# A one-layer language-model tower: the selective scan in two groups of two batches

**Profiler page.** One profiled execution on the slowest core, in us unless ns is written; L12 is line 12 of the kernel. 1 busy time (PEld: TensorE's weight loads), 2 busy tenths in 40 slices (PEclk: granted clock), 3 DMA queues, 4 the chain that ended last, 5 costly groups with the idle time before them and its releaser, 6 DMA issues.

```text
span 342.4 us, 5814 instructions
## 1 busy us (share of the span) xinstructions
PE 278.7 (81%) x1626; PEld 237.2 (69%) x1627; DVE 235.4 (69%) x643; ACT 167.4 (49%) x376; POOL 156.6 (46%) x168
## 2 busy tenths in 40 slices
PE   0869889882269998857999997999659989999982
PEld 0558668671166565656899896978559879999972
DVE  8789999999757967254157969687767554555550
ACT  1667697787325745647751525143314344444420
POOL 8349999999600062121021839350704714333332
PEclk9999999999568999989999999899969999999998
DMA  4493003000500000000001522022202542222110
GB/s 107 69 271 100 2 1 92 2 0 0 165 19 3 1 0 0 2 0 0 0 4 47 159 73 94 2 94 70 106 11 61 174 130 70 69 64 62 48 46 0
DMA packets 18297, 18.99 MB, mean 55 GB/s; under 512 B 5658, under 2 KB 15383, under 8 KB 18210
## 3 DMA queue, kind: packets, MB, share of 16 engines
q1 hardware_dynamic: 16338, 13.96, 15.6%
q0 software_dynamic: 1936, 4.76, 3.7%
HBM read 13.75 MB, written 6.04 MB: 58 GB/s over the span
## 4 chain that ended last, share of the span: by engine, by line
PE 33%; DVE 31%; issue 13%; POOL 10%; ACT 6%; DMA 3%; SPq 2%; DVEq 0%; POOLq 0%; ACTq 0%
PE ps L1399 28%; DVE acc L976 10%; POOL e L555 3%; PE ps L1672 2%; POOL sorted_rows L563 2%; DVE Av L1007 1%; POOL e L554 1%; DMA acc<-sorted_rows 1%; DVE BCz L1092 1%; DMA BCz<-in_L_ffn_W 1%; DVE stats L937 1%; DVE xch L1070 1%; POOL r L547 1%; ACT xB L759 1%; ACT acc L665 1%
## 5 line engine op out<-in xcount | busy, mean ns | idle before, releaser
L976 DVE SCALAR_TENSOR_TENSOR acc<-ps,convw,acc 128x511 f32<-128x511 f32 (+2 forms) x60 | 44.0, 746 | 2.2 <-ACT acc L665 0.7
L1399 PE MATMUL ps<-e,hidT 128*128 x228 | 38.5, 320 | 4.1 <-DVE cnt L1195 2.8
L1399 PE MATMUL ps<-e1r,rT 128*128 (+1 forms) x190 | 38.2, 348 | 2.1 <-DVE rT L1248 2.0
L1399 PEld LDWEIGHTS ps<-e,hidT 128*128 128x128 f32 x228 | 34.3, 197 | 5.0 <-issue 5.0
L1399 PEld LDWEIGHTS ps<-e1r,rT 128*128 128x128 f32 (+1 forms) x190 | 31.1, 193 | 7.3 <-issue 2.8
L1399 PE MATMUL ps<-m,xch 128*128 128x196 f32 x192 | 35.4, 343 | 0.7 <-ACT xch L831 0.7
L1399 PEld LDWEIGHTS ps<-m,xch 128*128 128x128 f32 x192 | 33.3, 198 | 1.3 <-ACT xch L831 1.1
L1399 PE MATMUL ps<-rT,m1r 128*128 128x512 f32 x120 | 29.2, 400 | 2.0 <-ACT BCz L736 2.0
L601 POOL DMA_INDIRECT out_h<-acc,ids x19 | 18.9, 996 | 25.6 <-DVE acc L1363 24.5
L1399 PE MATMUL ps<-uT,winr 128*128 128x512 f32 x100 | 27.7, 407 | 2.6 <-DVE uT L969 2.6
L831 ACT ACTIVATE xch<-ps 128x512 f32<-128x512 f32 x24 | 14.2, 596 | 31.8 <-PE ps L1399 31.8
(11 more groups left out here) (250 smaller groups left out, 673.0 us busy)
## 6 DMA issues: line engine op xcount, KB each, us to landing
BCz<-in_L_ffn_W SPq DMA_DIRECT2D x4, 576.0 KB, 4.2
acc<-sorted_rows SPq DMA_DIRECT2D x19, 98.0 KB, 2.1
acc<-sorted_rows SPq DMA_DIRECT2D x19, 96.0 KB, 2.0
stg<-in_L_ffn_W SPq DMA_DIRECT2D x4, 384.0 KB, 3.5
stg<-in_L_ffn_W SPq DMA_DIRECT2D x8, 192.0 KB, 4.0
sorted_rows<-sorted_rows SPq DMA_DIRECT2D x4, 194.0 KB
m<-in_L_attn_mlp_W SPq DMA_DIRECT2D x1, 576.0 KB, 5.5
stg<-in_L_attn_mlp_W SPq DMA_DIRECT2D x1, 384.0 KB, 5.2
```

Of the source, the lines that this page charges most:

```text
L976: ins = V.scalar_tensor_tensor(acc[:, n % 3, d:S], ps[:, n % 3, 0:S - d], convw[:, n % NCT, k:k + 1], acc[:, n % 3, d:S], ALU.mult, ALU.add)
L1399: return T.matmul(o, l, r, start=start, stop=stop)
```

**Old kernel.**

| | before |
|---|---|
| time, median of 3 | 343.44 us (342.67 to 343.56) |
| the profiled execution | 344.2 us, span 342.4 us |
| mean granted TensorE clock | 0.952 |
| TensorE busy | 278.7 us, 81% of the span |
| VectorE busy | 235.4 us, 69% |
| ScalarE busy | 167.4 us, 49% |
| GpSimd busy | 156.6 us, 46% |
| chain of waits, by engine | TensorE 33%, VectorE 31%, issue 13%, GpSimd 10%, ScalarE 6% |

**Reference program.**

```python
h = tok_embedding(token_ids)                       # 4 x 512 tokens, 192 wide, looked up by row and column
x = layernorm(h)
# Mamba-2 block, one head of 384 channels, state 128
z, xBC, dt = split(rmsnorm(x, norm1_w) @ in_proj_W)
dt  = softplus(dt + dt_bias)
xBC = silu(causal_conv1d(xBC, conv_w, 4 taps) + conv_b)      # 384 x, 128 B, 128 C channels
xs, B, C = split(xBC)
state = state * exp(dt_t * A) + dt_t * outer(x_t, B_t)       # over the 512 tokens of a batch
y_t   = state @ C_t + D * x_t
y = rmsnorm(y * silu(z), ssm_norm_w) @ out_proj_W
res = x + y
h = h + gelu(rmsnorm(res, norm2_w) @ mlp_W1) @ mlp_W2        # 192 -> 768 -> 192
# mixture of 4 experts, top 1
x2 = layernorm(h);  e = argmax(x2 @ Wg + bg)
out = h + gelu(x2 @ W1[e] + b1[e]) @ W2[e] + b2[e]
```

**Change tried.** The scan's unit is a chunk of one batch, and units go in the order of `unit(k)`: the four chunks of batches 0 and 1 in turn, then those of batches 2 and 3. Units 0 to 5 stand in the convolution's last six steps, 6 and 7 behind it. All z projections are done by step 13; softplus runs for each group, at steps 6 and 15. Decays are made by batch (four chunks at a time) and not by chunk, GpSimd preparing them. The first group's output projection, its normalization and the first six MLP tiles stand among units 8 to 15. The sum for the gate's mean moves from GpSimd to VectorE; the split of the MLP's first weight, and that of the experts' second weights, from GpSimd to ScalarE and VectorE. One staging buffer is left for the experts' first weights, in another order. The amount of matrix work is the same.

```diff
+def unit(k):
+    g, i = divmod(k, UNITS)          # UNITS = 8, PAIR = 2
+    c, p = divmod(i, PAIR)
+    return g, c, p
+def tile_of(k):
+    g, c, p = unit(k)
+    return (PAIR * g + p) * TB + c
...
+        Z_STEPS = {0: (0, 1), 1: (2, 3), 3: (4, 5), 4: (6, 7), 8: (8, 9), 9: (10, 11), 12: (12, 13), 13: (14, 15)}
+        TURN_STEPS = {1: 1, 6: 2, 10: 3}
+        XTOK_STEPS = {6: 0, 7: 1, 8: 2, 9: 3, 11: 4, 12: 5, 13: 6, 14: 7, 16: 8, 17: 9, 18: 10, 19: 11}
+        SCAN0 = 14
...
 # GpSimd
+            def segments(b):
...
+                for k in range(2):
+                    last = g.tensor_tensor(av[:, k], upto[:].to_broadcast([P, TB, P]),
+                                           per_token(decayr[:, k, w].bitcast(F32)).to_broadcast([P, TB, P]), ALU.mult)
+            def mask_decays(b):
+                e = ex[b // PAIR][:, 0, b % PAIR]
+                link(g.tensor_tensor(e, e, per_token(dt[:, b * TB:(b + 1) * TB]).to_broadcast([P, TB, P]), ALU.mult))
+                g.tensor_tensor(e, e, upto[:].to_broadcast([P, TB, P]), ALU.mult).then_inc(s["lm_ready"], 1)
...
+            dt_in(0)
...
+            dt_out(0)
+            segments(0)
+            segments(1)
...
+            for b in range(PAIR):
+                chunk_ends(b)
+                mask_decays(b)
+            scale_b(0, 0)
+            for b in range(PAIR):
+                scale_c(b)
+            dt_in(1)
+            scale_b(0, 1)
+            centre_gate()
+            dt_out(1)
+            segments(2)
+            gate_dots(0)
+            first_gates()
+            scale_b(0, 2)
+            gate_dots(1)
+            pow_gate(0)
+            gate_dots(2)
+            segments(3)
+            for b in range(PAIR, NB):
+                chunk_ends(b)
+            pow_gate(1)
+            scale_b(1, 0)
+            for b in range(PAIR, NB):
+                scale_c(b)
+            gate_dots(3)
+            scale_b(1, 1)
+            pow_res(0)
+            gate_dots(4)
+            scale_b(1, 2)
+            pow_res(1)
+            gate_dots(5)
+            pow_gate(2)
             split_expert(0)
+            pow_gate(3)
             split_expert(1)
-            pow_gate(0)
+            pow_res(2)
             split_expert(2)
...
                 pow_second(q)
                 if q:
                     scatter(q - 1)
-                if q < NE // 2:
-                    for e in (2 * q, 2 * q + 1):
-                        split_second(e)
 # ScalarE
+            act.wait_ge(s["ld_m1"], 6 * 16)
+            A.activation(m1r[:, 0, :], stg0[:, 0, :], ACT.Identity, scale=n2A[:, 0:1])
+            A.activation(m1r[:, 2, :], stg0[:, 1, :], ACT.Identity, scale=n2B[:, 0:1]).then_inc(s["m1_hi"], 1)
...
+            for n in range(NB * NCT):
+                tap(n)
+                if n == 6:
+                    softplus(0)
+                elif n == 10:
+                    decays(0)
+                    decays(1)
+                elif n == 15:
+                    softplus(1)
+                if n:
+                    silu(n - 1)
+                for m in Z_STEPS.get(n, ()):
+                    z_silu(m)
+                if n in TURN_STEPS:
+                    u_hi(TURN_STEPS[n])
+                k = n - SCAN0
+                if k >= 1:
+                    square(k - 1)
+                if k >= 2:
+                    keep_turned(k - 2)
+                if n in XTOK_STEPS:
+                    xtok(XTOK_STEPS[n])
...
+            silu(NB * NCT - 1)
+            decays(2)
...
+            decays(3)
...
 # VectorE
+            for step in range(NB * NCT):
+                conv(step)
...
+                k = step - SCAN0
+                if k == -1:
+                    mask(0)
+                if k >= 0:
+                    if k % 2:
+                        mask((k + 1) // 2)
+                    gate_and_state(k)
+                if k == NB:
+                    gate_factors(0)
+            m1_lo()
...
+            gate_and_state(6)
+            gate_and_state(7)
+            gate_factors(1)
+            mask_decays(2)
+            mask_decays(3)
+            residual(0, 0)
+            residual(0, 1)
+            mask(TB)
...
 # TensorE
+            for n in range(NB * NCT):
...
                 project_xbc(b, c)
+                for m in Z_STEPS.get(n, ()):
+                    pe.wait_ge(s["uT_split"], m // TB + 1)
+                    project_z(m // TB, m % TB)
+                if n == 9:
+                    seg(0)
+                if n == 10:
+                    seg(1)
+                if n in TURN_STEPS:
+                    if n == 10:
+                        pe.wait_ge(s["e_ready"], 1)
+                    turn_u(TURN_STEPS[n])
+                k = n - SCAN0
+                if k == -1:
+                    bc(0)
+                if k >= 0:
+                    scan(k)
+                if k >= 2:
+                    turn_gated(k - 2)
+                if n in XTOK_STEPS:
+                    xtok(XTOK_STEPS[n])
...
+            seg(2)
+            xtok(12)
+            scan(6)
+            turn_gated(4)
+            xtok(13)
+            seg(3)
+            scan(7)
...
+            for k in range(UNITS, 2 * UNITS):
+                scan(k)
+                if k < UNITS + 2:
+                    out_proj(1, 2 * (k - UNITS))
+                    out_proj(1, 2 * (k - UNITS) + 1)
+                else:
+                    turn_gated(k - 2)
+                if k == 11:
                     turn_res(0)
+                for n in {12: (0,), 13: (1, 2), 14: (3, 4), 15: (5,)}.get(k, ()):
+                    mlp_up(n)
```

More of the change, by code:

```diff
@@ L69 @@
 HG = D + NE
+PAIR = 2
+UNITS = PAIR * TB
+GROUPS = NB // PAIR
+E1_ORDER = (1, 2, 0, 3)
+def unit(k):
[5 more added lines that the diff above has]
+    return (PAIR * g + p) * TB + c
 def build(nc, a, out):
@@ L464, in _, with normalise @@
             g.memset(winr[KB:P, 3, :].bitcast(F32), 0.0).then_inc(s["win_zero"], 1)
[L465 to L471, removed]
+            g.memset(m1r[KB:P, 3, :].bitcast(F32), 0.0).then_inc(s["m1_zero"], 1)
+            pool.wait_ge(s["m1_zero"], 1)
+            def normalise(b):
                 pool.wait_ge(s["rstd_ready"], b + 1)
@@ L491, in _ @@
[L491 to L510, removed]
@@ L511, in _, with dt_in @@
-            link(g.tensor_tensor(wgb[:], wgb[:], wg_sum[:, 0:1, :].to_broadcast([P, D, NE]), ALU.subtract))
-            for c in range(HT):
+            for b in range(NB):
+                pool.wait_ge(s["var_ready"], b + 1)
+                g.tensor_tensor(rstd2[:, b], var2[:, b], mhalf[:, 0:2 * TB].rearrange("p (a t) -> p a t", a=2),
+                                ALU.pow).then_inc(s["rstd_ready"], 1)
+                if b:
+                    normalise(b)
+            def dt_in(gr):
+                w = slice(gr * UNITS, (gr + 1) * UNITS)
+                pool.wait_ge(s["ld_scal"], 48)
+                pool.wait_ge(s["z_copied"], (gr + 1) * UNITS)
+                link(g.tensor_scalar(dtx[:, w], dg[:, w, DTC], scal[:, 0:1], None, ALU.add))
+                link(g.tensor_scalar(dta[:, w], dtx[:, w], 0.0, 2.0, ALU.max, ALU.mult))
+                link(g.tensor_tensor(dta[:, w], dta[:, w], dtx[:, w], ALU.subtract))
+                g.tensor_scalar(dtx[:, w], dtx[:, w], 0.0, None, ALU.max).then_inc(s["dt_abs"], 1)
@@ new lines, in dt_out @@
+            def dt_out(gr):
+                w = slice(gr * UNITS, (gr + 1) * UNITS)
+                pool.wait_ge(s["dt_abs"], gr + 1)
+                pool.wait_ge(s["dt_exp"], gr + 1)
+                g.tensor_tensor(dt[:, w], dtx[:, w], dtl[:, w], ALU.add).then_inc(s["dt_ready"], 1)
+                pool.wait_ge(s["dt_ready"], gr + 1)
+                link(g.tensor_scalar(decay[:, w], dt[:, w], scal[:, 3:4], -1.0, ALU.mult, ALU.mult))
+                link(g.tensor_copy(decayr[:, 0, w], decay[:, w]))
+                link(g.tensor_tensor(decayr[:, 1, w], decay[:, w], decayr[:, 0, w].bitcast(F32), ALU.subtract))
@@ L722, in square, with decays @@
+            def decays(b):
+                for k, bank in enumerate(seg_banks(b)):
+                    act.wait_ge(s["seg_psum"], 2 * b + k + 1)
+                    last = A.activation(ex[b // PAIR][:, k, b % PAIR], ps[:, bank, :].rearrange("p (c t) -> p c t", t=P),
+                                        ACT.Exp)
+                last.then_inc(s["e_ready"], 1)
             def square(k):
-                c, b = divmod(k, NB)
-                m = b * TB + c
+                m = tile_of(k)
                 act.wait_ge(s["gated"], k + 1)
@@ L769, in square_res @@
                              ).then_inc(s["ssq2_done"], 1)
[L771 to L791 removed]
+            for n in range(NB * NCT):
[20 more added lines that the diff above has]
+                    xtok(XTOK_STEPS[n])
+                if n == NB * NCT - 2:
+                    first_norm_again(0)
+            xtok(12)
+            silu(NB * NCT - 1)
+            decays(2)
+            square(5)
+            keep_turned(4)
```

(254 more changed lines are left out.)

593 lines of the change are left out of this document (261 added, 332 removed).

**Predicted.** No one engine bounds 24 to 167.5 us; 109 us of TensorE work at 80% use takes 136, ending 7.5 us earlier. With 0.5 us added behind it: 343.4 - 7.0 = 336.4 us, range 325 to 348.

**Effect.** Run time went up by 3.7%.

| | before | after |
|---|---|---|
| time, median | 343.06 us (341.84 to 343.56) | 355.75 us (353.57 to 358.60) |
| ratio | | 1.0369, 95% interval 1.0294 to 1.0445 |
| the profiled execution | 344.2 us, span 342.4 us | 353.57 us, span 351.8 us |
| mean granted TensorE clock | 0.952 | 0.953 |
| TensorE busy | 278.7 us | 284.6 us |

The change is 12.7 us slower. Of these 9.4 us, 1.9 lie ahead of the convolution's first VectorE step (27.87 us before, 29.77 after), in a stretch in which other executions of both kernels differ as much.

The account below looks back on a forecast made before the run.

Parts of the forecast that it names:

- The other way that the forecast named: Convolution: ScalarE's and GpSimd's in-order queues hold back taps and masks; TensorE use 73%, up-projection ends at 173, kernel 349 us.
- TensorE's hole between 74 and 104 us: Wait for last convolutions, step size, decays and masks: 16.2 us TensorE idle, to be filled by first group's scan and projections.
- The five extra table loads: Convolution on ScalarE: softplus and decays there cost about five more table loads of 1.28 us each.
- the assumed TensorE use of 80%: From 24 us to the first up-projection's end: 109 / 0.8 = 136 us, ending at 160 instead of 167.5.
- 109 us of work in 136: Same stretch: 112.6 us of TensorE work, less 3.6 us at full clock, leaves 109, forecast to take 136 us.
- the 93% of the old scan: Kernel before, 104 to 145 us: TensorE paces the scan, busy 38.0 of 41 us; not expected after the change.
- 0.5 us: Behind the first up-projection: added because the second expert weights' split moves from GpSimd to ScalarE and VectorE.

**Why the prediction was wrong.**

The forecast was 336.4 us, 7 us faster, with a range up to 348; measured were 355.75 us, 12.7 us slower. The other way that the forecast named, at 349 us, lay just outside its range.

**The main cause.** ScalarE and TensorE work their streams in order, and the change put long work ahead of the convolution's next tap: pairs of z projections on TensorE and their silus on ScalarE, and eight table loads of 1.28 us on ScalarE, where the kernel before had three, at the convolution's end. VectorE, which had set the convolution's pace, waited 27.6 us for taps, against 0.7 us before. With the z pairs one channel tile later alone the kernel took 348.73 us, with the loads away alone 351.59, with both 340.74, less than the 344.4 us of the kernel before run beside them. Neither does it alone: each holds steps of its own. Part of what a z pair costs is not its work: the first pair of a batch stands on TensorE until VectorE has written that batch's tokens, 7.5 us in all, and holds the next channel tile meanwhile.

**What was right.** TensorE's hole between 74 and 104 us, 16.2 us idle, was there to be filled, and the scan fills it: TensorE is busy 23.5 of those 30 us after, 13.8 before. The five extra table loads and the z projections crowded into 14 steps were named, and so was the way to the other side: ScalarE's queue holding back taps, TensorE's use falling to 73%, the first up-projection ending at 173 us. It ended at 173.4. That it fits so closely is in part luck: 1.9 us of the delay lie ahead of the convolution, where executions differ anyway.

**The step that failed.** It is the assumed TensorE use of 80% from 24 us to the end of the first up-projection, 109 us of work in 136. Measured by the same 109 us it was 73%, in 149.4 us. The 80% was chosen between the 93% of the old scan and the 73% of the other way that the forecast named, and not added up from anything: the loads and the z projections lowered it as busy time (ScalarE was busy 37.5 of 50 us before), with no term for the taps that they hold back. ScalarE had as much room after, 36.9 of 50 us; what counted was where in the order the work stood. With the two holds away the use was 109 / 135.2 = 81%, and the up-projection ended at 159.2 us where 160 was forecast. That does not make the 80% right for the kernel as it stands: the forecast had counted five more table loads in, and that run has none of them. With the loads kept and only the z pairs moved the up-projection ended at 167.4 us, a use of 76%.

**A second error, behind the up-projection.** The forecast charged 0.5 us there; in the profiled executions it was 3.5 us. One staging buffer instead of two, with its splits placed on GpSimd behind a power that waits for the scan, brought the last expert's weight to ScalarE so late that TensorE stood 3.73 us in the next up-projection and then ran at a granted clock of 0.74. With the splits placed earlier that hole was gone, and the kernel took 352.04 us, 1.3% less by the ratios; how much of this is the hole and how much the scatter of the runs is not settled. With all three edits it took 336.79 us, ratio 0.9822. That this is within half a microsecond of the forecast is luck: the forecast had five more table loads in it, and this run has none in the convolution. The runs without loads use cheap copies for the exponentials and the logarithm, so that time is not one that the whole computation reaches.

**What stays open.** How the remaining time divides is not settled. With both holds away VectorE still waits 13.3 us for taps: 7.1 us at steps 17 to 19, where the scan's units stand between the taps, 3.4 at step 11 behind the first decays, and 1.5 at step 14 behind two z pairs that the edit left there. So the scan inside the convolution has a price too, which no run took apart. From the last convolution step to the first unit of the second group there are 18 us (119.4 to 137.5 us after the change, 103.6 to 121.7 with both holds away); no run took that stretch apart either.

**What to carry to other kernels.**

Filling one engine's hole is worth what the pacing engine does not pay for it. When work is moved into a paced loop, look at what stands in each in-order stream between one delivery to the pacing engine and the next, and place the moved work behind that delivery; busy shares with room in them did not show it here. Look also at what the moved work itself waits for: a z pair that waits for VectorE holds all that stands behind it on TensorE. Inside this loop a function from another table cost its load and the load back, 1.28 us each, in front of everything that follows on ScalarE; in the kernel before, where VectorE waited 0.55 us behind them, taking softplus's three loads away changed nothing (343.45 us against 343.10).

**What the runs showed of the hardware.**

**Exponential, then logarithm: two loads.** ScalarE after, at step 6:

```profile
47.73 0.77 ACT L807 ACTIVATE acc<-ps,convb,convw 128x512 f32<-128x512 f32 x1
48.52 1.28 ACT L833 ACT_TABLE_LOAD   x1
49.81 0.21 ACT L833 ACTIVATE dte<-dta 128x8 f32<-128x8 f32 x1
...
50.12 1.28 ACT L838 ACT_TABLE_LOAD   x1
51.41 0.21 ACT L838 ACTIVATE dtl<-dte 128x8 f32<-128x8 f32 x1
51.63 1.28 ACT L818 ACT_TABLE_LOAD   x1
52.93 0.63 ACT L818 ACTIVATE xch<-acc 128x512 f32<-128x512 f32 x1
```

One softplus over 8 columns takes 4.4 us, 3.84 of them in three loads: for the exponential, for the logarithm, and back for silu. The Trainium skill (ScalarE: Activation LUTs, "Table sets: the hidden batching unit") gives one load for a logarithm followed by an exponential, since one set holds both; here, with the exponential first, the trace shows two. The same page, under "What ACT_TABLE_LOAD costs", gives 1283 ns for a load, which agrees, and about 1380 ns more for a drain, which does not show here: the load begins 0.02 us after the tap's end, and the function 0.01 us after the load.

**The clock fell behind a stop of TensorE.** TensorE did almost nothing from 50 to 55 us, and the next 9 us were granted 0.58, most of it the lower of the two levels. Windows of the kernel after, and its two z pairs that follow:

```profile
50.00:55.00 5.00, 0.11 (x1) 0.00 (x0) 3.95 (x5) 4.96 (x10) 2.90 (x7) 0.73 0.01 2
55.00:64.00 9.00, 7.88 (x27) 6.70 (x28) 5.78 (x8) 4.65 (x10) 4.22 (x6) 0.58 0.00 0
```

```profile
59.37 3.46 PE L1545 MATMUL ps<-winr,uT 128*128 128x390 f32 x10 [1.08 <-DVE uT L1134]
...
64.27 1.95 PE L1545 MATMUL ps<-winr,uT 128*128 128x390 f32 x10
```

The first pair takes 3.46 us, the second, at full clock, 1.95, and the tap of step 9 waits for the first. The table loads are not needed for this: without them the first pair took 3.62 us, at a granted clock of 0.50, behind the 4.19 us for which it waited for VectorE.

**VectorE beside GpSimd.** In the kernel before with copies in its softplus, eight multiplications of one shape took 4.65 us while GpSimd was splitting weights for most of that time, and 1.65 us while it was idle; the kernel before shows the same two times. No run took the cause apart.

```profile
87.74 4.65 DVE L1007 TENSOR_SCALAR Av<-upto,decayr 128x128 fp32r<-128x128 f32 x8
...
101.57 1.65 DVE L1007 TENSOR_SCALAR Av<-upto,decayr 128x128 fp32r<-128x128 f32 x8
```
